# New places for every stage on all engines, an earlier read of the deciding word, and the last block's two stores swapped between ScalarE and SyncE

**Profiler page.** The page is one execution under the profiler, slowest core; times in us unless marked ns, Lnnn a source line. Parts: engine busy times, 40 slices in busy tenths (PEclk is TensorE's granted clock), DMA queues, the critical chain, the costliest instruction groups (busy, mean ns, idle before and its releaser), DMA issues.

```text
span 175.9 us, 4938 instructions; the slowest of 8 cores (174.1 to 175.9 us)
## 1 busy us (share of the span) xinstructions
PE 164.3 (93%) x1525; PEld 127.2 (72%) x1525; DVE 137.3 (78%) x655; ACT 120.4 (68%) x262; POOL 84.7 (48%) x231
## 2 busy tenths in 40 slices
PE   7998997989999999999999999999999999988980
PEld 3457874558667786988888799789778878775570
DVE  7495999998497869759896987779979997357851
ACT  2227887457967977887788788967776788942230
POOL 5150299798731865187464817561413333131420
PEclk9999999999999999999999999999999999999997
DMA  4858436764766688536733663375622001001003
GB/s 77 218 126 213 132 103 171 185 159 111 177 183 161 178 182 192 156 87 151 158 89 78 151 175 87 101 188 111 172 71 67 0 4 47 0 0 47 0 12 87
DMA packets 16051, 20.28 MB, mean 115 GB/s; under 512 B 3615, under 2 KB 15703, under 8 KB 16023
## 3 DMA queue, kind: packets, MB, share of 16 engines
q1 hardware_dynamic: 15459, 19.51, 44.5%
q10 hardware_dynamic: 564, 0.43, 1.2%
HBM read 12.24 MB, written 7.68 MB: 113 GB/s over the span
## 4 chain that ended last, share of the span: by engine, by line
PE 71%; DVE 16%; ACT 4%; issue 4%; POOL 3%; DVEq 0%; ACTq 0%
PE logits_ps L824 7%; PE back_ps L904 6%; PE score_ps L778 6%; PE logits_ps L826 5%; PE mix_ps L855 5%; PE front_ps L758 4%; PE mix_ps L853 4%; PE back_ps L952 4%; PE back_ps L935 4%; DVE masked L1594 3%; PE logits_ps L828 3%; PE score_ps L1019 3%; PE front_ps L764 3%; PE mix_ps L869 2%; PE mix_ps L733 2%
## 5 line engine op out<-in xcount | busy, mean ns | idle before, releaser
L1594 DVE CUSTOM_DVE_ANT_0 masked<-score_ps,later 125x125 bf16<-125x125 f32 x192 | 57.1, 349 | 6.1 <-PE score_ps L781 5.5
L1185 ACT ACTIVATE probs<-logits_ps 125x375 f32<-125x375 f32 x96 | 41.8, 484 | 9.9 <-PE logits_ps L828 9.2
L824 PE MATMUL logits_ps<-later_keys_t,ident_b 125*125 125x250 bf16 x96 | 27.5, 286 | 0.6 <-ACT queries L1174 0.4
L1174 ACT COPY queries<-logits_ps 12x1000 bf16<-12x1000 bf16 x24 | 23.6, 984 | 6.2 <-PE logits_ps L804 4.9
L826 PE MATMUL logits_ps<-queries,keys 108*125 108x250 bf16 x96 | 26.1, 272 | 0.0
L778 PE MATMUL score_ps<-keys,queries 96*125 96x250 bf16 x96 | 24.8, 281 | 0.8 <-DVE peak L1594 0.5
L828 PE MATMUL logits_ps<-queries,keys 108*125 108x125 bf16 x96 | 20.9, 218 | 0.0
L1314 POOL TENSOR_TENSOR left<-whole,parts 128x250 f32<-128x250 f32 x21 | 13.7, 654 | 14.7 <-ACT parts L1160 14.7
L781 PE MATMUL score_ps<-keys,queries 96*125 96x125 bf16 x96 | 19.9, 219 | 0.0
L824 PEld LDWEIGHTS logits_ps<-later_keys_t,ident_b 125*125 125x125 bf16 x96 | 12.9, 135 | 7.0 <-ACT probs L1185 2.6
L778 PEld LDWEIGHTS score_ps<-keys,queries 96*125 96x125 bf16 x96 | 12.9, 134 | 6.5 <-DVE peak L1594 3.4
(11 more groups left out here) (191 smaller groups left out, 380.7 us busy)
## 6 DMA issues: line engine op xcount, KB each, us to landing
parts_kept<-parts SPq DMA_DIRECT2D x32, 187.5 KB, 3.8
queries<-parts_kept SPq DMA_DIRECT2D x48, 93.8 KB, 2.3
keys<-parts_kept SPq DMA_DIRECT2D x24, 125.0 KB, 2.6
keys<-parts_kept SPq DMA_DIRECT2D x24, 62.5 KB, 2.4
out<-result SPq DMA_DIRECT2D x7, 168.0 KB
w_i<-in_w_t SPq DMA_DIRECT2D x2, 576.0 KB, 10.0
frames<-in_frames SPq DMA_DIRECT2D x8, 93.8 KB, 5.1
wqk<-in_wqk ACTq DMA_DIRECT2D x1, 288.0 KB, 5.1
```

What stands on the lines that cost most here:

```text
L824: mm(bank[:, 0:NT], ident_b[0:TB, 0:TB], later_keys_t[:], start=True, stop=False, skip_group_check=True)
L1174: nc.scalar.copy(queries[r % 2][rows, g * GROUP:(g + 1) * GROUP, :].rearrange("p h (b n) -> p h b n", n=TB), turned[:, :, 0:TB].unsqueeze( ...
L1185: nc.scalar.activation(probs[G % 2][:, j, :], logits_ps[0:TB, m % 2, 0:TRI], ACT.Exp, scale=HD ** -0.5).then_inc(exp_done, 1)
L1594: last = v.tensor_tensor_reduce(masked[n % 2][:, keys_of], score_ps[0:TB, n % 2, keys_of], later[:, TB - b * TB:2 * TB], 1.0, MASKED, ALU. ...
```

**Old kernel.**

| what | before |
|---|---|
| median of 3 runs (lowest to highest) | 177.82 us (177.54 to 178.75) |
| the profiled execution's own time / its span on the slowest core | 177.78 / 175.9 us |
| spans of the 8 cores | 174.1 to 175.9 us |
| busy share of TensorE (PE), VectorE (DVE), ScalarE (ACT), GpSimd (POOL) | 93%, 78%, 68%, 48% |
| chain that ended last, by engine | PE 71%, DVE 16%, ACT 4%, issue 4%, POOL 3% |
| granted TensorE clock, mean of a core | 0.993 to 1.0 |

**Task.**

```python
frames = x[:, idx]; fft = rfft(frames * window)
h = log((fft.real**2 + fft.imag**2) @ mel.T + 1e-6) @ dct.T @ w_proj + b_proj
n = layernorm(h)
q, k, v = split_heads(n @ wq.T + bq), split_heads(n @ wk.T + bk), split_heads(n @ wv.T + bv)
h = h + merge(softmax(causal(q @ k.T / 4)) @ v) @ wo.T
q8 = clip(round(layernorm(h) / 0.02), -128, 127)
code = clip(round((q8 @ W1.T + b1) * M1) - 10, -128, 127)
h = h + (gelu_lut[code + 128] + 120) @ W2.T * 1e-4 + b2
```

**Modification.** All tables of places are replaced. The tail of the lists, for instance: row 6's second feed-forward product (`PE_FFN2` positions 402, 403) moves to 400, 401, before ScalarE's chunks of the last row's first block; its result on DVE (`DVE_RESULT`) moves from behind both of the last row's `DVE_LAST_STEPS` to between them; the fills near the end go from 4 at 406 to 1 at 404 and 2 at 407. In the SyncE program the load of the deciding word moves from before the last row's stores to before row 6's store. The second block of the last row is stored in two pieces, of 112 and 13 of its 125 tokens: ScalarE now stores the 112 (before: 13) and SyncE the 13 (before: 112).

```diff
-PE_SPECTRUM = (0, 5, 7, 10, 13, 19, 25, 29)
-PE_MEL = (3, 9, 12, 17, 21, 27, 32, 35)
-PE_EMBED = (4, 16, 20, 24, 28, 31, 34, 37)
+PE_SPECTRUM = (0, 5, 7, 10, 14, 19, 24, 26)
+PE_MEL = (3, 9, 13, 17, 20, 28, 30, 33)
+PE_EMBED = (4, 16, 21, 25, 29, 32, 35, 39)
...
-PE_FFN2 = (175, 177, 217, 218, 268, 269, 310, 312, 354, 357, 383, 385, 402, 403, 406, 407)
+PE_FFN2 = (163, 165, 229, 231, 281, 284, 323, 325, 361, 362, 385, 386, 400, 401, 406, 407)
 PE_LAST_TURN = (392, 393)
-PE_LAST_CODES = (398, 401)
-PE_LAST_FFN1 = (399, 400, 404, 405)
+PE_LAST_CODES = (398, 403)
+PE_LAST_FFN1 = (399, 402, 404, 405)
 PE_END = 408
 FILL_FIRST = 8
-FILL_AT = (1, 1, 4, 4, 5, 34, 38, 38, 38, 38, 38, 40, 40, 41, 43, 45, 50, 50, 76, 88, 88, 397, 397, 397,
-    397, 398, 398, 399, 406, 406, 406, 406)
+FILL_AT = (1, 1, 4, 4, 5, 30, 37, 37, 37, 37, 37, 37, 41, 41, 41, 41, 43, 45, 50, 50, 70, 397, 397, 397,
+    397, 398, 398, 399, 404, 407, 407)
...
-DVE_RESULT = (105, 127, 153, 178, 205, 217, 234)
+DVE_RESULT = (100, 133, 163, 187, 207, 218, 233)
 DVE_LAST_ATTN = (223, 225)
 DVE_LAST_STATS = (224, 226)
 DVE_LAST_CODES = (227, 230)
-DVE_LAST_CODES_T = (229, 231)
-DVE_LAST_STEPS = (232, 233)
+DVE_LAST_CODES_T = (229, 232)
+DVE_LAST_STEPS = (231, 234)
 DVE_LAST_RESULT = (235, 236)
...
             def store(r):
 
+                if r == LAST - 1:
+                    more_steps.append(load_more_steps(sp))
                 if r == LAST:
-                    more_steps.append(load_more_steps(sp))
                     sp.wait_ge(result_half, 1)
                     for rows in (slice(0, TB_EVEN), slice(TB_EVEN, TB)):
                         sp.dma_start(out[r, 0, rows], result[rows, r, 0]).then_inc(result_out, 16)
                     sp.wait_ge(result_ready, ROWS)
-                    sp.dma_start(out[r, 1, 0:TB_EVEN], result[0:TB_EVEN, r, 1]
+                    sp.dma_start(out[r, 1, TB_EVEN:TB], result[TB_EVEN:TB, r, 1]
                                  ).then_inc(result_out, 16)
...
             act.wait_ge(result_ready, ROWS)
-            act.dma_start(out[LAST, 1, TB_EVEN:TB], result[TB_EVEN:TB, LAST, 1]
+            act.dma_start(out[LAST, 1, 0:TB_EVEN], result[0:TB_EVEN, LAST, 1]
                           ).then_inc(result_out, 16)
```

More of the change, by code:

```diff
@@ L67 @@
 PE_BASE = 61
[L68 to L73, removed]
[4 rows of a table removed]
-PE_SHIFT = (55, 65, 76, 90, 101, 116, 122, 142, 162, 176, 191, 203, 224, 237, 249, 270, 283, 299,
-    311, 325, 339, 344, 363, 374)
@@ L80 @@
-PE_LOGITS = (59, 60, 62, 63, 70, 71, 74, 75, 81, 82, 85, 86, 96, 97, 99, 103, 110, 111, 117, 118,
[4 rows of a table removed]
[L85 to L90, removed]
@@ L91 @@
-PE_FFN1 = (144, 158, 167, 197, 206, 213, 241, 255, 259, 285, 298, 302, 328, 342, 348, 366, 371, 375,
+PE_MASK = 12
+PE_TURN = (8, 27, 40, 53, 100, 139, 194, 246)
+PE_PROJECT = (11, 15, 18, 31, 34, 36, 43, 46, 49, 57, 64, 69, 104, 107, 115, 143, 151, 159, 199,
+    203, 209, 250, 254, 258)
+PE_VALUES = (22, 23, 37, 38, 50, 51, 74, 75, 118, 120, 168, 175, 214, 218, 267, 270)
+PE_SCORES = (41, 42, 44, 45, 47, 48, 52, 54, 56, 58, 65, 67, 72, 73, 77, 79, 81, 83, 86, 87, 90, 92,
[4 rows of a table added]
+PE_SHIFT = (55, 66, 80, 91, 103, 117, 133, 149, 167, 180, 192, 205, 222, 233, 247, 268, 280, 293,
+    309, 322, 336, 350, 363, 376)
@@ new lines @@
+PE_LOGITS = (59, 60, 62, 63, 70, 71, 76, 78, 84, 85, 88, 89, 95, 96, 99, 101, 108, 111, 112, 116,
[4 rows of a table added]
+PE_MIX = (68, 82, 93, 106, 126, 132, 154, 178, 182, 211, 224, 236, 260, 271, 279, 301, 310, 316,
+    340, 344, 351, 378, 382, 387)
+PE_BACK = (97, 102, 136, 148, 186, 193, 240, 249, 288, 295, 319, 324, 356, 364, 389, 390)
+PE_TURN2 = (105, 153, 208, 256, 300, 330, 370)
+PE_OUT = (109, 110, 169, 170, 225, 226, 261, 262, 302, 303, 334, 335, 374, 375, 394, 395)
+PE_CODES = (129, 189, 241, 292, 333, 367, 388)
@@ L92 @@
+PE_FFN1 = (135, 142, 150, 195, 204, 221, 248, 269, 274, 296, 306, 311, 339, 347, 352, 372, 377, 381,
     391, 396, 397)
-PE_FFN2 = (175, 177, 217, 218, 268, 269, 310, 312, 354, 357, 383, 385, 402, 403, 406, 407)
+PE_FFN2 = (163, 165, 229, 231, 281, 284, 323, 325, 361, 362, 385, 386, 400, 401, 406, 407)
 PE_LAST_TURN = (392, 393)
-PE_LAST_CODES = (398, 401)
-PE_LAST_FFN1 = (399, 400, 404, 405)
+PE_LAST_CODES = (398, 403)
+PE_LAST_FFN1 = (399, 402, 404, 405)
 PE_END = 408
 FILL_FIRST = 8
-FILL_AT = (1, 1, 4, 4, 5, 34, 38, 38, 38, 38, 38, 40, 40, 41, 43, 45, 50, 50, 76, 88, 88, 397, 397, 397,
-    397, 398, 398, 399, 406, 406, 406, 406)
@@ L102 @@
[L102 to L111, removed]
[4 rows of a table removed]
@@ L116 @@
[L116 to L120, removed]
+FILL_AT = (1, 1, 4, 4, 5, 30, 37, 37, 37, 37, 37, 37, 41, 41, 41, 41, 43, 45, 50, 50, 70, 397, 397, 397,
+    397, 398, 398, 399, 404, 407, 407)
+ACT_TABLES = 28
+ACT_POWER = (0, 3, 4, 6, 9, 15, 18, 20)
+ACT_LOG = (1, 5, 8, 12, 14, 21, 23, 26)
@@ new lines @@
+ACT_HID = (2, 11, 16, 19, 22, 25, 30, 32)
+ACT_PART0 = (7, 10, 13, 24, 27, 29, 33, 34, 35, 40, 43, 46, 65, 68, 72, 88, 90, 95, 115, 118, 120,
+    143, 144, 146)
+ACT_VALUES = (17, 31, 36, 59, 81, 107, 137, 162)
+ACT_SHIFT = (37, 44, 51, 57, 64, 73, 82, 89, 99, 105, 112, 119, 128, 135, 142, 152, 161, 167, 175,
+    183, 189, 197, 204, 210)
+ACT_EXP = (38, 39, 41, 42, 47, 48, 49, 50, 53, 54, 55, 56, 60, 61, 62, 63, 69, 70, 71, 74, 75, 76,
[4 rows of a table added]
+ACT_RAW = (45, 52, 58, 67, 77, 80, 91, 104, 106, 121, 129, 136, 147, 154, 160, 169, 176, 180, 190,
+    193, 198, 212, 216, 219)
@@ L121 @@
+ACT_MIXED = (66, 98, 127, 145, 168, 186, 207)
+ACT_SIGNS1 = (85, 124, 153, 174, 196, 211, 222)
+ACT_SIGNS2 = (92, 130, 157, 177, 201, 215, 223)
 ACT_LAST_MIXED = (220, 221)
@@ L126 @@
 DVE_OWN = 2
-DVE_LATER = 14
+DVE_LATER = 13
 DVE_KEYS = (4, 5, 6, 7, 9, 10)
@@ L131 @@
 DVE_QKV = 11
-DVE_LOOKUP = (21, 23, 25, 27, 28, 30, 36, 43)
+DVE_LOOKUP = (19, 22, 24, 26, 27, 28, 36, 43)
 DVE_BASE = 47
[L134 to L137, removed]
[4 rows of a table removed]
[L142 to L150, removed]
-DVE_RESULT = (105, 127, 153, 178, 205, 217, 234)
+DVE_STATS = (8, 16, 18, 20, 23, 25, 29, 30)
+DVE_PARTS = (14, 15, 17)
+DVE_NORM = (12, 21, 31, 41, 66, 86, 116, 141)
+DVE_MAXIMA = (32, 33, 34, 35, 38, 39, 40, 42, 45, 46, 48, 49, 51, 52, 53, 54, 56, 57, 58, 59, 61,
[4 rows of a table added]
+DVE_JOIN = (37, 44, 50, 55, 60, 68, 76, 82, 92, 97, 105, 113, 121, 126, 136, 145, 151, 160, 169,
+    177, 186, 196, 203, 212)
+DVE_DIVIDE = (64, 67, 88, 90, 111, 118, 140, 144, 165, 168, 182, 185, 204, 208, 220, 221)
+DVE_ATTN = (69, 102, 131, 152, 173, 191, 214)
+DVE_STATS2 = (70, 103, 132, 153, 174, 193, 215)
+DVE_CODES = (75, 109, 135, 159, 181, 198, 217)
+DVE_CODES_T = (79, 112, 139, 166, 190, 210, 219)
+DVE_STEPS = (84, 119, 148, 172, 195, 213, 222)
+DVE_STEP = (91, 129, 156, 178, 201, 216, 228)
+DVE_RESULT = (100, 133, 163, 187, 207, 218, 233)
 DVE_LAST_ATTN = (223, 225)
@@ L161 @@
 POOL_MASK = 1
[L162 to L169, removed]
+POOL_ROOT = (2, 3, 4, 5, 6, 8, 16, 18)
+POOL_LEFT = (7, 10, 13, 19, 21, 25, 30, 33, 37, 43, 46, 50, 56, 59, 63, 71, 75, 77, 86, 87, 92)
+POOL_PART2 = (11, 14, 17, 22, 26, 29, 32, 35, 39, 45, 48, 53, 60, 62, 65, 74, 78, 80, 90, 91, 94)
+POOL_PART1 = (9, 12, 15, 20, 24, 27, 31, 34, 38, 44, 47, 52, 58, 61, 64, 72, 76, 79, 88, 89, 93)
+POOL_SPLIT = (23, 28, 36, 40, 41, 42, 54, 55, 57, 66, 69, 70, 73, 81, 84, 85, 95, 97, 99, 101, 102,
+    105, 106, 108)
+POOL_ROOT2 = (49, 67, 82, 96, 100, 104, 109)
+POOL_BASE = (51, 68, 83, 98, 103, 107, 110)
 POOL_LAST_ROOT = (111, 112)
@@ L172 @@
 POOL_END = 115
-SP_FIRST = (4, 8, 11, 19, 21, 28, 34, 41)
-SP_REST = (5, 10, 12, 20, 24, 29, 36, 42)
-SP_LOAD = (6, 7, 9, 13, 14, 15, 16, 17, 18, 22, 23, 25, 26, 27, 30, 32, 33, 35, 38, 39, 40, 44, 45,
+SP_FIRST = (4, 8, 11, 16, 23, 28, 34, 40)
+SP_REST = (5, 10, 15, 17, 24, 30, 36, 42)
+SP_LOAD = (6, 7, 9, 12, 13, 14, 18, 19, 20, 21, 22, 25, 26, 27, 31, 32, 33, 35, 38, 39, 41, 43, 44,
     46)
-SP_RESULT = (31, 37, 43, 47, 48, 49, 50, 51)
+SP_RESULT = (29, 37, 45, 47, 48, 49, 50, 51)
 SP_WEIGHTS = (0, 1, 2, 3)
```

**Predicted.** TensorE was taken to bound the kernel through the middle, with no gain there. Gains of 0.2 us at the start and 0.1 + 0.45 + 0.25 in the tail, 1.0 of 177.82 us, gave 176.8 us, range 175.4 to 178.4.

**Outcome.** The edit saved 1.2% of the run time.

| what | before | after |
|---|---|---|
| median of 20 runs each (lowest) | 178.41 us (177.54) | 176.13 us (175.55) |
| ratio, 95% interval | | 0.9881 (0.9854 to 0.9908) |
| spans of the 8 cores | 174.1 to 175.9 us | 172.6 to 173.9 us |
| median span of the 8 cores | 174.7 us | 173.0 us |
| busy share of PE, DVE, ACT, POOL | 93%, 78%, 68%, 48% | 95%, 79%, 69%, 48% |

The kernel after is 1.2% faster, by about 2.1 us. The ratio leaves out executions in which the cores of one die were slower than the others at a lower clock, so it differs a little from that of the two medians. The span of the slowest core, which sets the device time, fell by 2.0 us (175.9 to 173.9).

A forecast was written before the change was run, and what follows sets the result against it.

The forecast's parts named there:

- the four terms that were counted: Start and tail: gains of 0.2 us at the start, then 0.1, 0.45 and 0.25 us in the tail; 1.0 us together.
- the middle counted as nothing: Middle of the span: TensorE is busy all 20.00 us from 100 to 120, so a new order gains nothing.
- The start, given 0.2 us: From 20 to 30 us no engine is full; TensorE's idle 1.1 us may be won or lost, counted as 0.2 gain.
- The last row's order, given 0.1 us: Tail: row 6's result ends about 0.5 us earlier, but the last result still waits for thresholds and product; 0.1 us.
- the stores, given 0.45 + 0.25 us: Last stores: word read earlier saves 0.45 us before the first block's stores; SyncE's short last piece saves 0.25 us.
- The rival, 179 us by a start gone wrong: Start: VectorE or GpSimd late, TensorE idles about twice 1.1 us; about 179 us. Slower by over 1%: 0.13.

**Why the prediction was right in direction and too small.**

The change made the kernel 1.2% faster (95% interval 0.9 to 1.5%), 176.1 us against 178.4. The forecast was 1.0 us of gain, with 176.8 us as the likeliest time, 175.4 to 178.4 as the range, and "within 1%" as the likeliest class at 0.63. The time lies in the range; the gain was twice as large and fell into the class that had 0.24. That the time was missed by only 0.7 us is in part luck: it was counted down from 177.82 us, the median of 3 executions, and over 20 the kernel before took 178.41. The parts were off in both directions: the four terms that were counted, 1.0 us together, brought 0.52 us by the medians of the cores, and the part in between, counted as nothing, brought 1.27.

**Main cause.** Half of the gain, 0.91 us, was made in the last 5 us ahead of the last row's back, from place 382 of the 408 in TensorE's list (the last two logits, row 5's second feed-forward product and the last two mixes follow) to the last row's first transpose: 4.82 us before, 3.91 after, on each core within 0.02 us. With only TensorE's places 340 to 387 and the matching steps of the other engines taken from the new order, this stretch took 3.91 us; with only those put back into the kernel after, 4.83. It takes two moves that paid only together. One is the last mix but one ahead of row 5's feed-forward products, so that matmuls and not idle time cover ScalarE's copy between the last two mixes. The other is row 6's attention output 3.3 us earlier (150.19 against 153.45; 0.8 us of it is the lead that this core already has at place 382) and its codes ahead of row 5's result on VectorE. The moved mix alone gave 5.24 us, with the codes put first as well 4.65, and all of the new order from 340 on but the moved mix 5.40. In the last of these row 5's product also stood 0.70 us for a late threshold, so how the 0.91 us divides between the moves stays open.

**The step that failed: the middle counted as nothing.** The prediction said that where TensorE is busy for the full 20 us from 100 to 120, a new order removes no work. That is true of that window (20.00 us again after), and from place 72 to 340, 93 us long, the gain was 0.27 us. But it was carried over to everything between 30 us and the tail, where 1.27 us were won. From 138 to 160 us TensorE was busy for 20.54 us of 22 before and for 21.62 after; its idle gaps of 0.56 us ahead of the last mix and 0.62 us for row 6's codes stood in the timeline, just ahead of the stretch that was read closely, and the diff moved exactly those steps.

**The start, given 0.2 us.** Its size was off by little: in the median place 45 of TensorE's list is reached at 32.58 us in both kernels, and 0.10 us was won from 45 to 72. The cores scatter by more than that ahead of place 45 (32.23 to 33.85 us before); the slowest core reached it 0.42 us earlier. TensorE's idle time at 20 to 30 us fell from 1.14 to 0.23 us, partly by fills in the gap, and nothing of it shows at place 45 in the median.

**The last row's order, given 0.1 us.** 0.05 us measured. Row 6's result did leave VectorE earlier, at 167.31 us against 169.81, 0.8 us more than the 1.7 us lead at the last row's first transpose (0.5 was forecast), but the last result still waited for its own thresholds and product.

**The second step that failed: the stores, given 0.45 + 0.25 us.** Issuing did become shorter by that much and more: the last issue ends 0.40 us after the last result, before 1.33 (medians). The sum took this for the end. The end waits for the landing, and that moved by less: the stores' part shrank by 0.37 us in the kernel after, and by 0.18 us in the kernel that had only the store changes (by 0.08 to 0.16 against the experiments that kept the old stores). The long piece, which is what lands last, starts to be issued 0.03 us after the last result and no longer 0.88. But from there to the end of SyncE's wait for the stores it takes 2.4 us on ScalarE, against 1.9 on SyncE before (medians of the 8 cores), so 0.47 of the 0.85 us is lost again; why, no run shows. Nor is the length of a piece what makes its issue long: ScalarE took 0.36 us for the short piece and 0.37 for the long one, and SyncE's last issue, read as 0.61 us on one core, took 0.35 to 0.66 us on the eight. SyncE's wait for the stores grew as its issues shrank: on core 6 the landing wait lasted 1.4 us before and 2.3 us after. Views of waits, before and after:

```profile
SPq L507 <- DMA out<-result: 1.4, 1, 1.4
```

```profile
SPq L507 <- DMA out<-result: 2.3, 1, 2.3
```

The Trainium skill says in "DMA: Bandwidth & Descriptors", section "Anatomy of one DMA", written for transfers that GpSimd issues, that one has a fixed cost of about 2.0 us, most of it until the write is confirmed. The traces of these stores, issued by SyncE and ScalarE, agree as to size, with the 1.9 and 2.4 us above.

**The rival, 179 us by a start gone wrong,** did not happen. The median span fell by 1.7 us and the device time by 2.1 us, as the device time goes by the slowest core: its span fell by 2.0 us, 0.42 of it ahead of place 45, where the cores scatter most.

**What to carry to other kernels.**

That an engine is full for 20 us says nothing about the 20 us behind it. Where pipelined rows run dry, list for each step near the hand-over what comes due last (data, the bank that it writes, the copy in between) and check which of them the diff moves. Here two came due within 0.12 us; moving one alone cost 0.42 us, and the order that moved both gained 0.91. Of a last store, count from the start of the longest piece's issue to its landing, and look at both: here 0.85 us were won at the start and 0.47 lost behind it. An order that is good as a whole can't be judged by swapping in a part: three of the five partial orders tried were slower over places 340 to 389 than either whole order.

**What the runs showed of the hardware that was not expected.**

VectorE's scaling of one block (125x192, f32; the hidden state less its mean, times a factor, for each token: the step ahead of the codes) took 0.37 us in most rows, but 1.05 us where a long sum of GpSimd (125x384) had just begun: in the kernel before the sum ran from 157.78 for 1.01 us and the scaling that began at 157.86 ended at 158.91, 0.12 us behind it; its twin took 0.37. The pair thus needed 1.33 us against 0.66 in the kernel after, and it lay on row 6's chain. In the run with the mix moved alone the first scaling began ahead of the sum (158.00) and took 0.37 us, the second began behind the sum's start (158.16) and took 1.07. The kernel after has it too, in earlier rows: a scaling that began 0.38 us behind the sum's start took 0.75 us and one that began 0.22 us behind it 0.90, and both ended 0.12 us behind the sum. Short steps of GpSimd (0.2 to 0.3 us) that were under way did not lengthen a scaling: one that began at 98.04 us before, in a step from 97.93 to 98.19, took 0.37. The Trainium skill, "SBUF — State Buffer", section "Who interferes with whom", says that VectorE in a 2-port mode and GpSimd share a pair of ports as a lock, and that the one issued second blocks fully. By that rule, the traces agree for the long sums: the second waits out the first. With the short steps no such wait is seen. Putting the codes ahead of row 5's result also keeps GpSimd's sum, which follows that result, away from the scaling.
